# Splitting the query projections on GpSimd instead of on ScalarE and VectorE, in a cross-attention kernel

### Which function is being tuned?

```python
# x [8, 512, 320], ctx_2048 [8, 64, 512], fside_S_0 [512]; 20 heads of 16, fp32
text_ehs = encoder_hidden_states[:, :-NUM_TOKENS]     # 60 tokens
ip_ehs = encoder_hidden_states[:, -NUM_TOKENS:]       # 4 tokens
q = heads(hidden_states @ W_q)
k_t = heads(text_ehs @ W_k)
v_t = heads(text_ehs @ W_v)
probs_t = jax.nn.softmax(jnp.einsum('bhsd,bhtd->bhst', q, k_t) * attn_scale, axis=-1)
text_out = jnp.einsum('bhst,bhtd->bhsd', probs_t, v_t)
k_ip = heads(ip_ehs @ W_k_ip)
v_ip = heads(ip_ehs @ W_v_ip)
attn_scores = jnp.einsum('bhsd,bhnd->bhsn', q, k_ip) * attn_scale
qsem = _l2norm(jnp.einsum('bhst,bte->bhse', probs_t, text_ehs))
sem = jnp.einsum('bhse,bne->bhsn', qsem, _l2norm(ip_ehs))
probs_ip = jax.nn.softmax(attn_scores + 0.5 * sem, axis=-1) * spatial_mask[None, None, :, None]
ip_out = jnp.einsum('bhsn,bhnd->bhsd', probs_ip, v_ip)
out = (text_out + ip_out) @ W_out + b_out + residual   # residual = x
```

### What does the change do?

For halves 1 to 15, the projections q0 and q1 (four of the five groups of heads) are no longer split by ScalarE and VectorE out of PSUM. ScalarE copies each once, 128 by 256 in fp32, into a new buffer `q_full`, and that copy frees the PSUM bank; GpSimd makes the high and the low parts of its two groups from there, with a semaphore wait between steps, at the start of a tile. The fifth group (q2) and all of half 0 stay as they were. The slots of the tasks change: q projections from slots 3, 5, 8 to 0, 3, 5, x transposes from 0, 2 to 7, 8; the x transposes of a half are made two halves ahead instead of one, so those of half 1 move into the prologue. In a slot with x1, instead of q0, TensorE now does the table products before the small task.

```diff
--- before.py
+++ after.py
@@ -144,6 +144,7 @@
         xh = sb("xh", [P, QC, HALF], F32R)
         xl = sb("xl", [P, QC - 1, HALF], F32R)
         qs = sb("qs", [P, 2, GROUPS, HALF], F32R)
+        q_full = sb("q_full", [P, QC - 1, HALF])
         negmax = sb("negmax", [P, ERING, GROUP])
         e_sb = sb("e_sb", [P, ERING, GROUP * TOK])
         eT = again(place_w, TRING, 2 * P)
@@ -200,6 +201,7 @@
 
         xT_done, xT_hi, xT_lo = sem("xT_done"), sem("xT_hi"), sem("xT_lo")
         q_done, q_hi, q_lo = sem("q_done"), sem("q_hi"), sem("q_lo")
+        q_copied, q_part, q_split = sem("q_copied"), sem("q_part"), sem("q_split")
         ip_dif_made = sem("ip_dif_made")
 
         pool_turn = sem("pool_turn")
@@ -233,21 +235,34 @@
 
 
 
-        MISC_SLOTS = {0: ("x", 0), 1: ("o", 1), 2: ("x", 1), 3: ("q", 0), 4: ("at", 0),
-                      5: ("q", 1), 6: ("o", 0), 8: ("q", 2), 9: ("at", 1)}
+        def q_lo_at(m, half):
+
+            return q_lo, m + 1 if half == 0 else QC + half
+
+        def q_copied_at(m, half):
+
+            return q_copied, (QC - 1) * (half - 1) + m + 1
+
+        def q_split_at(m, half):
+
+            return q_split, (QC - 1) * (half - 1) + m + 1
+
+        MISC_SLOTS = {0: ("q", 0), 1: ("o", 1), 3: ("q", 1), 4: ("at", 0), 5: ("q", 2),
+                      6: ("o", 0), 7: ("x", 0), 8: ("x", 1), 9: ("at", 1)}
         TASK_TILE = {("o", 1): -3, ("at", 0): -2, ("o", 0): -2, ("at", 1): -1}
+        TASK_HALF = {"q": 1, "x": 2}
 
         def misc_task(u):
 
             h, hu = divmod(u, UNITS // HALVES)
             kind, n = MISC_SLOTS.get(hu, ("", 0))
-            if kind in ("x", "q") and 0 <= h + 1 < ALL_HALVES and u >= 0:
-                return kind, n, h + 1
+            if kind in ("x", "q") and TASK_HALF[kind] <= h + TASK_HALF[kind] < ALL_HALVES:
+                return kind, n, h + TASK_HALF[kind]
             if kind in ("at", "o") and 0 <= 2 * h + TASK_TILE[kind, n] < ALL_TILES - 1:
                 return kind, 0, 2 * h + TASK_TILE[kind, n]
             return "", 0, 0
 
-        MISC_ORDER = [("x", 0, 0), ("x", 1, 0), ("q", 0, 0), ("q", 1, 0), ("q", 2, 0), ("v", 0, 0)]
+        MISC_ORDER = [("x", 0, 0), ("x", 1, 0), ("q", 0, 0), ("q", 1, 0), ("q", 2, 0), ("v", 0, 0), ("x", 0, 1), ("x", 1, 1)]
         MISC_ORDER += [misc_task(u) for u in range(ALL_UNITS + UNITS) if misc_task(u)[0]]
 
         def misc_bank(task):
@@ -260,7 +275,8 @@
             if at < 0:
                 return None
             kind, n, index = MISC_ORDER[at]
-            return {"x": (xT_lo, 2 * index + n + 1), "q": (q_lo, 3 * index + n + 1), "v": (v_copied, PAIRS),
+            by_pool = kind == "q" and index > 0 and n < QC - 1
+            return {"x": (xT_lo, 2 * index + n + 1), "q": q_copied_at(n, index) if by_pool else q_lo_at(n, index), "v": (v_copied, PAIRS),
                     "at": (attnT_lo, index + 1), "o": (y_made, index + 1)}[kind]
 
         K_BANKS, U_BANKS = (5, 4, 3), (3, 4, 5, 3, 4, 5)
@@ -420,9 +436,25 @@
                 for n in ((), (), (), (), (), (0, 1), (2, 3), (4, 5))[k]:
                     tab_step(b + 1, n)
 
+            def split_q(half, m):
+
+                pool.wait_ge(*q_copied_at(m, half))
+                done = 4 * (QC - 1) * (half - 1) + 4 * m
+                for a in range(2):
+                    own, other = slice(64 * a, 64 * a + 64), slice(64 - 64 * a, P - 64 * a)
+                    c = 2 * m + a
+                    g.tensor_copy(qs[own, half % 2, c, :], q_full[own, m, :]).then_inc(q_part, 1)
+                    pool.wait_ge(q_part, done + 2 * a + 1)
+                    g.tensor_tensor(qs[other, half % 2, c, :], q_full[own, m, :], qs[own, half % 2, c, :].bitcast(F32),
+                                    ALU.subtract).then_inc(q_part, 1)
+                    pool.wait_ge(q_part, done + 2 * a + 2)
+                pool.sem_inc(q_split, 1)
+
             def tile(t):
 
                 builds(t, 0)
+                if t // 2 + 1 < ALL_HALVES:
+                    split_q(t // 2 + 1, t % 2)
                 b1, b2 = (t - 1) % 2, t % 2
                 if 0 <= t - 1 < ALL_TILES:
                     pool.wait_ge(rsum_made, t)
@@ -465,9 +497,16 @@
                 else:
                     nc.scalar.copy(xh[0:64, 2, :], ps[64:P, 0:HALF]).then_inc(xT_hi, 1)
 
+            def copy_q(half, m):
+
+                act.wait_ge(q_done, QC * half + m + 1)
+                if half > 1:
+                    act.wait_ge(*q_split_at(m, half - 1))
+                nc.scalar.copy(q_full[:, m, :], mi_ps[:, misc_bank(("q", m, half)), 0:HALF]).then_inc(q_copied, 1)
+
             def q_high(half, m):
 
-                act.wait_ge(q_done, 3 * half + m + 1)
+                act.wait_ge(q_done, QC * half + m + 1)
                 ps = mi_ps[:, misc_bank(("q", m, half)), :]
                 for a in range(QROWS[m] // 64):
                     last = nc.scalar.copy(qs[0:64, half % 2, 2 * m + a, :], ps[64 * a:64 * a + 64, 0:HALF])
@@ -533,6 +572,8 @@
             exps(1)
             act.wait_ge(pre_v, PAIRS)
             nc.scalar.copy(v_sb[:, PAIRS - 1, :], mi_ps[:, 1, 0:C]).then_inc(v_copied, 1)
+            x_hi(1, 0)
+            x_hi(1, 1)
             copy_eT(0)
             for n in range(6):
                 rows = 96 if n < 5 else B
@@ -549,7 +590,9 @@
                 kind, m, index = misc_task(u - 1)
                 if kind == "x":
                     x_hi(index, m)
-                if kind == "q":
+                if kind == "q" and m < QC - 1:
+                    copy_q(index, m)
+                if kind == "q" and m == QC - 1:
                     q_high(index, m)
                 if kind == "at":
                     act.wait_ge(attnT_done, index + 1)
@@ -599,7 +642,7 @@
                                     ALU.subtract).then_inc(xT_lo, 1)
 
             def q_low(half, m):
-                dve.wait_ge(q_hi, 3 * half + m + 1)
+                dve.wait_ge(q_hi, q_lo_at(m, half)[1])
                 ps = mi_ps[:, misc_bank(("q", m, half)), :]
                 for a in range(QROWS[m] // 64):
                     c = 2 * m + a
@@ -691,6 +734,8 @@
                     vip[:, :, 0:NDIF].unsqueeze(2).to_broadcast([rows, B, hp, NDIF]),
                     head_of_row[0:rows, 0:hp].unsqueeze(1).unsqueeze(3).to_broadcast([rows, B, hp, NDIF]),
                     ALU.mult).then_inc(vip_made, 1)
+            x_low(1, 0)
+            x_low(1, 1)
             maxima(2)
 
             def attnT_lows(t):
@@ -810,7 +855,8 @@
                 if t % TILES == 0:
                     pe.wait_ge(km_made, KM_STEPS * (u // UNITS) + c + 1)
                 if t % 2 == 0 and c % 2 == 0:
-                    pe.wait_ge(q_lo, 3 * half + c // 2 + 1)
+                    by_pool = half > 0 and c < GROUPS - 1
+                    pe.wait_ge(*(q_split_at(c // 2, half) if by_pool else q_lo_at(c // 2, half)))
                 q = qs[:, half % 2, c, P * (t % 2):P * (t % 2) + P]
                 for part in range(2):
                     last = mm(sc_ps[:, u % 2, 0:GROUP * TOK], q, km[:, parity, c, part, :], start=part == 0, stop=part == 1)
@@ -968,6 +1014,8 @@
             last.then_inc(pre_vip, 1)
             pe.wait_ge(q_lo, 2)
             v_product(PAIRS - 1, mi_ps[:, 1, :])
+            x_transposes(1, 0)
+            x_transposes(1, 1)
             pe.wait_ge(zeros_made, 6)
             e_transposes(0)
 
@@ -1004,7 +1052,7 @@
                         pe.wait_ge(u_lo_made, index // TILES + 1)
                     out_project(index, 1)
                 kind, n, index = misc_task(u)
-                early = (kind, n) == ("q", 0)
+                early = (kind, n) == ("x", 1)
                 if early and u < ALL_UNITS:
                     table_products(u)
                 if kind == "x":
```

### Where does the old version spend its time?

The page is one execution under the profiler, slowest core; times in us unless marked ns, Lnnn a source line. Parts: engine busy times, 40 slices in busy tenths (PEclk is TensorE's granted clock), DMA queues, the critical chain, the costliest instruction groups (busy, mean ns, idle before and its releaser), DMA issues.

```text
span 341.8 us, 9000 instructions
## 1 busy us (share of the span) xinstructions
PE 317.8 (93%) x2344; PEld 296.8 (87%) x2344; DVE 292.4 (86%) x2010; ACT 290.9 (85%) x1241; POOL 139.5 (41%) x301
## 2 busy tenths in 40 slices
PE   3999988899999999999999999999999999999974
PEld 3797857789998989899999999899999998989863
DVE  5656647899999999999999999999999999999973
ACT  2836678899999999998999999999999999999951
POOL 3033410454554454445444445354554554322241
PEclk9999999999999999999999999999999999999999
DMA  7950003001102020202011120202021102100001
GB/s 213 344 142 0 2 20 69 3 2 30 59 21 61 28 61 19 61 23 59 28 25 36 30 61 19 60 29 60 19 61 32 59 19 61 30 20 21 21 21 58
DMA packets 14618, 16.99 MB, mean 50 GB/s; under 512 B 2080, under 2 KB 14024, under 8 KB 14568
## 3 DMA queue, kind: packets, MB, share of 16 engines
q1 hardware_dynamic: 14568, 16.42, 16.0%
HBM read 10.55 MB, written 5.24 MB: 46 GB/s over the span
## 4 chain that ended last, share of the span: by engine, by line
PE 79%; ACT 12%; DVE 6%; issue 1%; DMA 1%; SPq 0%
PE gv_ps L837 21%; PE mi_ps L801 13%; PE mi_ps L872 12%; PE et_ps L824 11%; PE sc_ps L816 10%; ACT e_sb L481 6%; ACT qs L473 3%; PE mi_ps L783 2%; PE gv_ps L950 2%; PE mi_ps L850 1%; DMA place_ctx<-in_ctx 1%; DVE place_ctxT L624 1%; PE mi_ps L785 1%; DVE ktok L672 1%; PE sc_ps L930 1%
## 5 line engine op out<-in xcount | busy, mean ns | idle before, releaser
L481 ACT ACTIVATE e_sb<-sc_ps,negmax 128x60 f32<-128x60 f32 x640 | 147.7, 322 | 14.6 <-DVE negmax L616 12.6
L837 PE MATMUL gv_ps<-tab,place_w 128*128 128x162 f32 x640 | 114.6, 301 | 0.4 <-ACT place_ctxT L490 0.4
L624 DVE CUSTOM_DVE_ANT_0 place_ctxT<-gv_ps,e_sb 128x60 f32<-128x60 f32 x640 | 99.9, 212 | 9.8 <-PE gv_ps L837 9.1
L837 PEld LDWEIGHTS gv_ps<-tab,place_w 128*128 128x128 f32 x640 | 94.2, 190 | 0.9 <-issue 0.8
L816 PE MATMUL sc_ps<-km,qs 128*128 128x256 f32 x320 | 77.3, 323 | 0.2 <-DVE qs L606 0.2
L429 POOL TENSOR_TENSOR mixed<-place_ctxT,rsum 128x320 f32<-128x320 f32 x32 | 23.8, 744 | 123.0 <-DVE rsum L731 123.0
L824 PE MATMUL et_ps<-ident,e_sb 128*128 128x128 f32 x320 | 63.9, 281 | 9.8 <-ACT e_sb L481 9.0
L494 ACT COPY place_w<-et_ps 128x256 f32<-128x256 f32 x160 | 63.7, 398 | 0.3 <-PE et_ps L824 0.3
L616 DVE TENSOR_REDUCE negmax<-sc_ps 128x4 f32<-128x240 f32 x160 | 63.6, 398 | 0.0
L824 PEld LDWEIGHTS et_ps<-ident,e_sb 128*128 128x128 f32 x320 | 38.0, 140 | 20.2 <-ACT e_sb L481 15.8
L624 DVE DVE_READ_ACCUMULATOR2_ANT quad<- 128x1 f32 x640 | 53.0, 83 | 0.0
(11 more groups left out here) (152 smaller groups left out, 537.5 us busy)
## 6 DMA issues: line engine op xcount, KB each, us to landing
x_nat<-in_x SPq DMA_DIRECT2D x16, 320.0 KB, 3.3
out<-place_w SPq DMA_DIRECT2D x32, 160.0 KB, 1.8
place_ctx<-in_ctx SPq DMA_DIRECT2D x4, 256.0 KB, 4.3
place_w<-in_L_xattn_W_v SPq DMA_DIRECT2D x1, 640.0 KB, 7.3
place_w<-in_L_xattn_W_k SPq DMA_DIRECT2D x1, 640.0 KB, 8.6
place_w<-in_L_xattn_W_k_ip SPq DMA_DIRECT2D x1, 640.0 KB, 10.0
place_w<-in_L_xattn_W_v_ip SPq DMA_DIRECT2D x1, 640.0 KB, 9.6
place_ctxT<-in_L_xattn_W_out SPq DMA_DIRECT2D x1, 640.0 KB
```

Source lines behind the costliest of these rows:

```text
L481: last = nc.scalar.activation(e_sb[:, slot, TOK * j:TOK * j + T], sc_ps[:, bank, TOK * j:TOK * j + T], ACT.Exp, bias=negmax[:, slot, j:j + 1])
L624: last = v.tensor_tensor_reduce(out=junk[:, u % 2, j, 0:T], in0=gv_ps[:, u % 2, TABW * j:TABW * j + T], in1=e_sb[:, u % ERING, TOK * j:TOK ...
L837: last = mm(gv_ps[:, u % 2, 2 * TABW * r:2 * TABW * r + 2 * TABW], eT[:, u % TRING, P * r:P * r + P], tab[:, b % 2, h:h + 2, :].rearrange( ...
```

### What were the times without the change?

| what | before |
|---|---|
| time, median of three | 343.29 us (342.98 to 343.63) |
| the profiled execution | 343.5 us, span 341.8 us |
| busy in the span | PE 317.8, DVE 292.4, ACT 290.9, POOL 139.5 us |
| busy in the stretch 140 to 180 us | PE 39.13, DVE 37.36, ACT 37.48, POOL 19.13 of 40 us |
| chain that ended last | PE 79%, ACT 12%, DVE 6% of the span |
| chain between 140 and 180 us, by line | L837 27.6%, L801 17.3%, L872 14.7%, L824 12.6%, L816 12.6%, ACT L481 4.6%, ACT L473 4.6% |
| granted TensorE clock | 1.00 in every stretch |

### Faster or slower?

The kernel now needs 2.5% less time.

| what | before | after |
|---|---|---|
| time, median of six | 343.46 us (342.83 to 343.81) | 334.66 us (333.55 to 336.18) |
| the profiled execution | 343.5 us, span 341.8 us | 335.09 us, span 333.1 us |

The ratio is 0.975, with an interval of 0.9725 to 0.9775: the kernel became 8.8 us faster.

What follows compares the result with a forecast made beforehand. The prediction took TensorE as the loop's bound, busy 39.13 of 40 us. From 343.3 us it took 7 us of waits and refills and added 1.5 us for the prologue: about 338 us, between 332.5 and 343.6 us.

Steps and rivals of the forecast that it cites:

- the refills behind them: TensorE in the loop: after each of 21 waits the pipeline refills, some 0.2 us each; with the waits 13 us at most.
- The waits for exponentials: TensorE in the loop, mostly one wait a half for exponentials ScalarE makes late behind two q casts: 9.0 us in 21.
- The step that failed: Loop: savings on ScalarE and VectorE pay only as far as TensorE's waits vanish, half to two thirds, about 7 us.
- both reliefs: Work saved in the loop: ScalarE 0.7 us, VectorE 1.7 us a half; over 15 halves 10.5 and 25 us.
- The prologue: Before the loop: it gets the x transposes of half 1 with their bank waits, adding about 1.5 us.
- GpSimd's term: GpSimd's split, 2.6 us a tile; its product in even tiles 0.6 us late, absorbed by 0.8 us a tile of rnorm waits.
- The strongest rival: Split takes 4 us or more, late fused scores cost VectorE 0.5 us or more a half: about 345 us; slower overall 0.15.

### Why the kernel got faster, and what the prediction had right and wrong

**The cause.** The kernel gained 8.8 us, 343.5 to 334.7 us, in the largest part because four subtractions of q a half, 0.42 us each, left VectorE. With the same subtractions put back on VectorE, and the rest of the change kept, ScalarE's relief among it, the kernel took 342.9 us. With the tasks in their new slots but the old split it took 340.9 us: the new order of the tasks alone is worth 2.6 us, the move of the split 6.2 us. The 342.9 us overstate VectorE's share, as VectorE was busy 17.39 us of a half there and only 16.84 us before the change. An estimate by a straight line between that run and one with two subtractions a half put back (16.65 us busy, 336.9 us) gives 338.5 us at the 16.85 us of the kernel with the new slots alone. By it VectorE's load accounts for some 3.8 of the 6.2 us, and 2.4 us stay unassigned. In the loop a half of a batch fell from 17.97 to 17.41 us.

**The prediction forecast 338.0 us (332.5 to 343.6), faster; 334.7 us is inside.** The sum started from TensorE as the bound, busy 39.13 of 40 us, took its waits and the refills behind them as at most 13 us, and counted half to two thirds as won, 7 us. The size came out about right, as 14 halves gave 7.9 us, but not by the terms it was made of. The waits for exponentials fell only from 9.0 us in 21 to 5.2 us in 19; with the prediction's 0.2 us of refill for each, that is 4.2 us. Most of the gain lies where TensorE's records show it busy: between 100 and 300 us its busy time is 17.54 us of a half before and 17.15 us in the changed kernel, for the same matmuls, 5.4 us in 14 halves, and its idle time fell by 2.4 us. Delays shorter than a wait that shows were there too: in the chain of waits before, between 140 and 180 us, four pairs of transposes took 0.32 to 0.34 us where most others took 0.22, without an idle time before them. An estimate from the starts of TensorE's matmuls, each against the usual interval of its kind, gives 1.3 us lost a half before, of which 0.65 at the unit with that wait and the rest at three others, and 0.6 us after. So that 7 and 7.9 us agree is partly luck. TensorE is indeed the bound that is left: it is busy 39.46 of 40 us between 140 and 180 us of the changed kernel, and taking GpSimd's split away altogether brings the half only to 17.38 us.

**The step that failed is whose relief pays.** The prediction said that TensorE waits for exponentials that ScalarE makes late "behind two casts of q", and left half to a third of the waits standing "since ScalarE stays nearly full"; it gave VectorE's relief no part of its own. The trace of before does show that picture, with the two casts between the projection and the exponentials: start us, us.

```profile
161.60 0.75 ACT L473 CAST qs<-mi_ps 64x256 fp32r<-64x256 f32 x2 [0.39 <-PE mi_ps L801]
...
162.37 0.91 ACT L481 ACTIVATE e_sb<-sc_ps,negmax 128x60 f32<-128x60 f32 x4
...
163.34 0.44 PE L824 MATMUL et_ps<-ident,e_sb 128*128 128x128 f32 x2 [0.43 <-ACT e_sb L481]
```

But the casts themselves waited 0.39 us for a projection that stood behind the table products, so part of this was order. And that was one place in a half, while the exponentials need VectorE's maxima in every unit, ten times a half. A run of the changed kernel in which ScalarE made two more casts a half, 0.26 us of its queue each, a third to two thirds of what it had saved, took 334.5 us: nothing lost. That ScalarE's relief gives nothing at all is not shown by it, as the dose was partial; that it does not suffice is shown by the 342.9 us above. How VectorE's load acts is seen in the waits of ScalarE for maxima between 100 and 300 us: 7.3 us in the changed kernel, 14.6 us with the subtractions back. In the kernel before they were 7.8 us: both engines were equally full there, so that this wait, too, shows only a part. Two numbers of the profile before told of VectorE. It was busy 16.84 us in a half of 17.97 us, as full as ScalarE, and ScalarE's largest wait was for its maxima, 12.6 us in the page's row:

```profile
L481 ACT ACTIVATE e_sb<-sc_ps,negmax 128x60 f32<-128x60 f32 x640 | 147.7, 322 | 14.6 <-DVE negmax L616 12.6
```

VectorE was also the engine to lose the larger piece, and the prediction put both reliefs down as "off the bound".

**The prologue was counted at +1.5 us net; the net was a gain.** It did grow, by 0.94 us between the first scores and the first transposes of the loop. But the half behind it, which now has no x transposes with their copies and subtractions (and one q projection more), became 1.8 us shorter, 12.93 to 11.14 us; three waits of TensorE for exponentials in it, of 0.31, 0.76 and 0.22 us, are gone. Which part of the change took them away was not separated. Work moved from a loop into a prologue leaves a hole where it was, and the prediction counted only the one side. That is most of the 3.3 us between 338.0 and 334.7 us: it expected 1.5 us more there, and the start up to the end of that half became 1.2 us shorter.

**GpSimd's term was right in size and missed a side effect.** The split was estimated at 2.6 us a tile and took 2.46 us (152.35 to 154.81 us), and the product behind it did come late in the even tiles. That this is taken up by slack is shown: with the split left out the half was 17.38 us against 17.41. The strongest rival, a split of 4 us or more that holds up the fused scores and VectorE, did not come about: between 45 and 325 us VectorE waited 1.0 us in all for them. What the prediction did not see is that, by the trace, GpSimd's copies and subtractions stop some of VectorE's instructions. The timeline of the changed kernel: start us, us.

```profile
152.82 0.72 POOL L448 TENSOR_TENSOR qs<-q_full,qs 64x256 fp32r<-64x256 f32 x1
153.03 0.57 DVE L768 SCALAR_TENSOR_TENSOR guard<-place_ctxT 128x20 f32<-128x20 f32 x1
...
153.60 0.40 POOL L446 CAST qs<-q_full 64x256 fp32r<-64x256 f32 x1
153.71 0.33 DVE L775 TENSOR_TENSOR quadc<-quad,guard 128x20 f32<-128x20 f32 x1
```

The guard ends at 153.60 us, just behind GpSimd's subtraction (153.54), and the maximum at 153.71 + 0.33 = 154.04 us, just behind its cast (154.00). Their means between 100 and 300 us, with the split and then, in the run without it:

```profile
L768 DVE SCALAR_TENSOR_TENSOR guard<-place_ctxT 128x20 f32<-128x20 f32 x23 | 8.9, 389 | 0.0
L775 DVE TENSOR_TENSOR quadc<-quad,guard 128x20 f32<-128x20 f32 x23 | 8.2, 357 | 0.0
```

```profile
L771 DVE SCALAR_TENSOR_TENSOR guard<-place_ctxT 128x20 f32<-128x20 f32 x23 | 4.4, 189 | 0.0
L778 DVE TENSOR_TENSOR quadc<-quad,guard 128x20 f32<-128x20 f32 x23 | 2.7, 116 | 0.0
```

That is 0.2 and 0.24 us a tile, 0.9 us a half by the records and 0.5 us of VectorE's busy time (15.84 against 15.34 us). So VectorE got 1.0 us a half net of the 1.7 us that the subtractions took one by one. The Trainium skill, page "SBUF — State Buffer", section "Who interferes with whom", says that a VectorE instruction with two SBUF inputs contends with a GpSimd instruction that reads SBUF, and that the ports they share are an exclusive lock. The trace agrees: the two stretched instructions, 389 and 357 ns against 189 and 116 without the split, read only SBUF, and the subtractions put back out of PSUM, with one input there, kept their 0.423 us beside the same split.

**What stays open.** The moved split was tried only in the new slots; whether GpSimd could make the parts in time from the old ones wasn't tried. In the run with the four subtractions put back out of PSUM the bank of q is also free later, as it was before the change. TensorE's weight loads waited 1.0 us in 200 us for it, 1.3 us in 14 halves where the whole loss is 7.1 us, so the bank is the small part of what the waits show. The run with two subtractions between SBUF tiles holds no bank, and its half still grew by 0.15 us for 0.9 us more work. No run gave ScalarE its whole work back, and none relieved VectorE alone, so whether ScalarE's relief has a share in the 2.4 us above is open.

### What carries over to other kernels?

When TensorE is nearly full and two engines feed it unit by unit, count each feeder's busy time against the length of the unit before crediting the one whose name stands at the wait: the wait names the last link, and the feeder ahead of it can be the one that is short. Work moved to an idle GpSimd can pay even at 4.9 us a half for 1.7 us of VectorE and 0.8 us of ScalarE, if it reads only copies in SBUF and its result is needed later; but look which VectorE instructions read nothing but SBUF, as they are stretched meanwhile. To measure what relief of an engine is worth, put its work back with operands in the same memory: the same subtraction put back between SBUF tiles cost 20 us, from PSUM 8.2 us.

### What did the runs show of the hardware?

**A subtraction between SBUF tiles is not a stand-in for one from PSUM beside a busy GpSimd.** With 64x256 elements it took between 0.42 and 0.98 us, median 0.61, with four a half put back; from PSUM 0.417 to 0.429 us. With two a half put back between SBUF tiles the mean was 0.443 us, so it varies from one place in the kernel to another. The answers for the tile that each writes, between 100 and 300 us: min, median and max in ns.

```profile
L795 DVE TENSOR_TENSOR spare<-wq_nat x44: 419/606/975, 105.7 to 299.9; 64x256 f32<-64x256 f32 x44
```

```profile
L797 DVE TENSOR_TENSOR spare<-mi_ps,wq_nat x44: 417/424/429, 103.0 to 288.8; 64x256 f32<-64x256 f32 x44
```

**Longer ScalarE records did not mean a slower kernel.** The mean of the exponentials grew from 322 to 338 ns with the change and to 347 ns without GpSimd's split, in kernels whose halves were shorter. Why they grow is not shown.

**The granted clock fell at the end of some executions.** The last stretches of the changed kernel's profiled execution, whose last columns are the granted clock, DMA share and GB/s:

```profile
320.00:326.00 6.00, 3.53 (x20) 3.06 (x21) 3.59 (x18) 1.68 (x6) 2.72 (x8) 0.96 0.08 27
326.00:332.00 6.00, 3.56 (x14) 2.84 (x13) 1.27 (x3) 0.27 (x1) 0.22 (x1) 0.76 0.14 48
```

0.76 is a mean between the levels of 2.4 and 1.2 GHz. TensorE had been busy nearly without a break (39.48 of 40 us from 260 to 300 us) and then idle for a good part of the tail; in the profiled execution before the change it idled there as well (4.36 us busy of 6 from 331 to 337 us), and the clock stayed at 1.00. The last tile but one's nine output products took 2.23 us in the chain of waits here and 1.60 us before, at clock 1.00, and the six transposes behind them 1.60 against 0.88 us: 1.35 us lost. It did not come every time: two of the six executions of the changed kernel had a mean clock of 1.000 and spans of 331.6 and 331.9 us, the slowest one 0.989 and 334.2 us. So a good part of the spread of its times goes with the clock (that it lies in the tail each time was seen in one trace), and the gain at full clock is about 1 us larger than the median says: 343.46 us against 333.55 and 333.71.
